# Multi-query attention: the pair normalisation moves from VectorE to GpSimd, the fold of the sums goes, and the head loop is written out

### What is the reference?

```python
D_MODEL, H, DK, DV = (128, 16, 64, 64)
x = _layernorm(x)                       # x is (1, 2048, 128)
q = (x @ Wq + bq).reshape(B, S, H, DK)
k = x @ Wk + bk
v = x @ Wv + bv
scores = jnp.einsum('bshd,btd->bhst', q, k) / np.sqrt(DK).astype(x.dtype)
w = jax.nn.softmax(scores, axis=-1)
out = jnp.einsum('bhst,btd->bshd', w, v).reshape(B, S, H * DV)
return out @ Wo + bo
```

### Which lines change?

POOL no longer adds the two halves of a head's sums into one (`fold`). PE instead multiplies both halves with the one-hot weights and accumulates them in PSUM: 8 multiplications of 128x128 for 4. The multiply of `osum` by `share` leaves DVE and is done by POOL, between the third and the fourth of a head's 7 additions, in the same four heads of a group. The loop of 3 turns is written out on every engine, with constants in all waits.

```diff
-        def attention(engine, head):
+        def attention(head):
             for c in range(GROUP):
                 head(0, c)
-            with engine.Fori(0, NB - 1) as turn:
+            for turn in range(NB - 1):
                 for c in range(GROUP, GROUP + HEADS):
                     head(turn, c)
             for c in range(GROUP, 2 * GROUP):
                 head(NB - 1, c)
...
         def _(pool):
-            def fold(turn, c):
-                pool.wait_ge(pool_acc, turn * (HEADS * ADDS) + (c + 1) * ADDS)
-                nc.gpsimd.tensor_tensor(acc[:, c % 2, 0, :], acc[:, c % 2, 0, :], acc[:, c % 2, 1, :],
-                                        ALU.add).then_inc(folded, 1)
+            def normalise_pair(group, parity, k):
+
+                pool.wait_ge(share_in, group * 32 + 32)
+                pool.wait_ge(o_added, group * GROUP + 2 * k + 2)
+                nc.gpsimd.tensor_tensor(osum[:, parity, k, :], share[:, k, :], osum[:, parity, k, :],
+                                        ALU.mult).then_inc(normed, 1)
...
                 if follow(turn, c):
-                    sum_probabilities(turn, c, range(1, ADDS + 1))
-                    fold(turn, c)
+                    sum_probabilities(turn, c, range(1, 4))
+                    if c >= GROUP and 2 <= c % GROUP < 2 + PAIRS:
+                        normalise_pair(turn * 2 + c // GROUP - 1, (c // GROUP - 1) % 2, c % GROUP - 2)
+                    sum_probabilities(turn, c, range(4, ADDS + 1))
...
         def _(dve):
-            def normalise_pair(group, parity, k):
-
-                dve.wait_ge(share_in, group * 32 + 32)
-                dve.wait_ge(o_added, group * GROUP + 2 * k + 2)
-                V.tensor_tensor(osum[:, parity, k, :], share[:, k, :], osum[:, parity, k, :],
-                                ALU.mult).then_inc(normed, 1)
...
-                if c >= GROUP and 2 <= i < 2 + PAIRS:
-                    normalise_pair(earlier_group, parity, i - 2)
...
         def _(pe):
             def denominators(turn, c):
-                pe.wait_ge(folded, turn * HEADS + c + 1)
-                sum_columns(c, [acc[:, c % 2, 0, :]])
+                pe.wait_ge(pool_acc, turn * (HEADS * ADDS) + (c + 1) * ADDS)
+                sum_columns(c, [acc[:, c % 2, a, :] for a in range(2)])
```

More of the change, by code:

```diff
@@ L192, in build @@
          gt_psum, act1_ready, hid_ready, down_psum, down_added, kp_psum, khh_ready, kh_ready, kl_ready, vp_psum, v_copied, v_ready,
-         bo_added, q_psum, qh_ready, ql_ready, st_ready, p_ready, pv_done, pool_acc, folded, mx_ready, mx_free,
+         bo_added, q_psum, qh_ready, ql_ready, st_ready, p_ready, pv_done, pool_acc, mx_ready, mx_free,
          rowmax_ready, max_out, o_copied, o_added, den_psum, den_added, rden_ready, rden_out,
@@ L202, in build @@
             down_psum down_added kp_psum khh_ready kh_ready kl_ready vp_psum v_copied v_ready bo_added q_psum qh_ready ql_ready
-            st_ready p_ready pv_done pool_acc folded mx_ready mx_free rowmax_ready max_out o_copied o_added
+            st_ready p_ready pv_done pool_acc mx_ready mx_free rowmax_ready max_out o_copied o_added
             den_psum den_added rden_ready rden_out share_in spread shifted normed pj_psum ot_ready tp_psum wo_added
@@ L378, in _ @@
                 swap_keys(b, 1)
-            attention(sp, head)
+            attention(head)
             for b in range(NB):
@@ L555, in head @@
                 if follow(turn, c):
-                    sum_probabilities(turn, c, range(1, ADDS + 1))
-                    fold(turn, c)
+                    sum_probabilities(turn, c, range(1, 4))
+                    if c >= GROUP and 2 <= c % GROUP < 2 + PAIRS:
+                        normalise_pair(turn * 2 + c // GROUP - 1, (c // GROUP - 1) % 2, c % GROUP - 2)
+                    sum_probabilities(turn, c, range(4, ADDS + 1))
                 else:
                     sum_probabilities(turn, c, range(1, SUMMED + 1))
-            attention(pool, head)
+            attention(head)
             for b in range(NB - 1):
@@ L743, in _ @@
             place_max(0, 0, 1)
-            attention(act, head)
+            attention(head)
             save_output(0, ALL - 1)
@@ L1139, in _ @@
             dve.wait_ge(bo_added, 1)
-            attention(dve, head)
+            attention(head)
             last_group = ALL // GROUP - 1
@@ L1589, in _ @@
                 max_pair(0, 1, i)
-            attention(pe, head)
+            attention(head)
             last_group = ALL // GROUP - 1
```

### What does the profiler show before the change?

The page is one execution under the profiler, slowest core; times in us unless marked ns, Lnnn a source line. Parts: engine busy times, 40 slices in busy tenths (PEclk is TensorE's granted clock), DMA queues, the critical chain, the costliest instruction groups (busy, mean ns, idle before and its releaser), DMA issues.

```text
span 1712.6 us, 31797 instructions
## 1 busy us (share of the span) xinstructions
PE 1551.2 (91%) x11432; PEld 700.0 (41%) x11432; DVE 1106.5 (65%) x1610; ACT 950.9 (56%) x1149; POOL 1334.2 (78%) x703
## 2 busy tenths in 40 slices
PE   3899998999799999999998899999899998999988
PEld 2798875666223322332332233233223322333336
DVE  6995556556766667666756676676666667677712
ACT  4000103223477676667766776676677676677752
POOL 5894232111499999999999999999899999999991
PEclk8999998999799999999999999999999999999999
DMA  2101110000101121111112111201211121111100
GB/s 79 38 22 29 40 42 10 19 25 6 28 13 13 16 38 18 16 16 38 13 13 43 13 16 17 41 14 13 40 14 16 17 41 15 15 28 24 16 4 25
DMA packets 61099, 40.54 MB, mean 24 GB/s; under 512 B 28720, under 2 KB 56080, under 8 KB 60944
## 3 DMA queue, kind: packets, MB, share of 16 engines
q1 hardware_dynamic: 60512, 38.30, 13.3%
q10 hardware_dynamic: 432, 0.21, 0.1%
HBM read 25.19 MB, written 4.37 MB: 17 GB/s over the span
## 4 chain that ended last, share of the span: by engine, by line
PE 47%; DVE 22%; DMA 19%; issue 6%; ACT 4%; POOL 1%; DVEq 0%; SPq 0%; ACTq 0%; POOLq 0%
PE ps L1448 14%; DMA minus_max<-maxima 11%; DVE cmax L1032 10%; DMA maxima<-m 8%; PE ps L1389 5%; PE ps L1435 4%; PE ps L1311 3%; DVE qlow L1045 3%; ACT ps L679 3%; DVE osum L1053 2%; PE ps L1261 2%; PE ps L1203 2%; PE ps L1482 2%; PE ps L1468 1%; PE ps L1318 1%
## 5 line engine op out<-in xcount | busy, mean ns | idle before, releaser
L529 POOL TENSOR_TENSOR acc<-acc,pr 128x1024 f32<-128x1024 f32 x382 | 909.3, 2380 | 62.2 <-ACT pr L669 27.5
L1032 DVE TENSOR_REDUCE cmax<-ps 128x1 f32<-128x1024 f32 x512 | 626.3, 1224 | 332.4 <-PE ps L1435 328.1
L669 ACT ACTIVATE pr<-ps 128x1024 f32<-128x1024 f32 x512 | 499.2, 1021 | 221.2 <-PE ps L1411 208.8
L1448 PE MATMUL ps<-pr,vt 128*64 128x512 f32 x2048 | 495.9, 604 | 22.8 <-DVE osum L1053 15.4
L679 ACT ACTIVATE ps<-minus_max 128x1024 f32<-128x1024 f16 x256 | 263.1, 1028 | 134.7 <-DMA minus_max<-maxima 127.9
L1389 PE MATMUL ps<-qhh,khl 64*128 64x512 f16 x1024 | 307.4, 378 | 31.4 <-ACT ps L679 25.2
L1389 PE MATMUL ps<-qhh,klh 64*128 64x512 f16 x1024 | 303.2, 378 | 0.0
L1435 PE MATMUL ps<-khh,qhh 64*128 64x512 f16 x1024 | 205.8, 397 | 33.5 <-DVE cmax L1032 33.0
L1448 PEld LDWEIGHTS ps<-pr,vt 128*64 128x64 f32 x2048 | 127.0, 136 | 252.4 <-issue 176.8
L1389 PE MATMUL ps<-qlow,klh 64*128 64x512 f16 x512 | 193.5, 378 | 0.0
L1389 PE MATMUL ps<-qlow,khl 64*128 64x512 f16 x512 | 193.5, 378 | 0.0
(11 more groups left out here) (183 smaller groups left out, 1919.1 us busy)
## 6 DMA issues: line engine op xcount, KB each, us to landing
minus_max<-maxima SPq DMA_DIRECT2D x64, 128.0 KB, 4.3
share<-inverses SPq DMA_DIRECT2D x14, 512.0 KB, 5.9
qhh<-qhh SPq DMA_DIRECT2D x64, 64.0 KB, 1.9
qlow<-qlow SPq DMA_DIRECT2D x64, 64.0 KB, 1.9
scratch<-ukk SPq DMA_DIRECT2D x32, 96.0 KB, 2.0
sub<-scratch SPq DMA_DIRECT2D x64, 48.0 KB, 1.9
ew<-in_ew SPq DMA_DIRECT2D x24, 128.0 KB, 2.2
x<-in_x SPq DMA_DIRECT2D x4, 256.0 KB, 5.1
```

The source lines that it names most:

```text
L529: nc.gpsimd.tensor_tensor(acc[:, c % 2, :, :], first, pr[:, j, :, :], ALU.add).then_inc(pool_acc, 1)
L669: nc.scalar.activation(pr[:, j, :, :], ps[:, 2 * (j % 2):2 * (j % 2) + 2, :], ACT.Exp).then_inc(p_ready, 1)
L1032: V.tensor_reduce(cmax[:, c % 2, i // 2, i % 2:i % 2 + 1], ps[:, at:at + 2, :].rearrange("p b c -> p (b c)"), AX.X, ALU.max).then_inc(mx_f ...
L1448: last = mm(ps[DK * a:DK * (a + 1), OB, :], vt[:, t, :], pr[:, t // 2, a, :], start=(t < 2), stop=(t >= KT - 2))
```

### What were the times without the change?

| what | value |
|---|---|
| median of 3 runs | 1704.1 us (1697.01 to 1704.28) |
| the profiled execution, its own time | 1714.35 us |
| its span | 1712.6 us |
| busy, share of the span: PE | 1551.2 us, 91% |
| DVE | 1106.5 us, 65% |
| ACT | 950.9 us, 56% |
| POOL | 1334.2 us, 78% |
| 382 + 64 additions of 128x1024 on POOL (L529) | 909.3 + 150.7 us |
| 28 normalising multiplies on DVE (L1073), min/median/max | 679/2058/2829 ns |

### What did the forecast say?

The prediction took a loop through several engines, with the row maxima's 8 us through DRAM, as the bound; 1704 - 7 (multiplies) - 7 (loop) + 6 (denominators) = 1696, less perhaps 3 for lighter POOL: 1693 us, range 1677 to 1707.

### Did it help?

Run time went down by 0.98%.

The changed kernel took 1684.59 us (median of 7 runs, 1679.27 to 1691.08) against 1701.07 us before (1697.01 to 1704.28): 16.5 us less, ratio 0.9902, 95% interval 0.9881 to 0.9922. A second comparison gave 1676.34 against 1695.33 us, ratio 0.9891 (0.9867 to 0.9915).

A forecast was written before the change was run, and what follows sets the result against it.

The forecast's parts named there:

- GpSimd is busy but seldom last, so the 44 us it wins are idle time: Attention stage: POOL, without folds but with the multiplies, wins some 44 us, nearly all idle; perhaps 3 us gain.
- The loop's turns cost about 7 us: Attention loop: writing it out removes the 2.64 us gap at its turns; two returns and the exit, about 7 us.
- The multiplies on VectorE cost 1 us a group, 7 us: DVE behind the row maximum: about one in four of 28 multiplies shows on the chain; removal gains 7 us.
- The doubled denominator step costs 6 us: PE at a head's end: 0.36 us doubles in 63 heads, 23 us of work, a quarter counted, 6 us.
- A head waits for its maxima through DRAM: Between heads: the row maxima take about 8 us through DRAM, only then can ACT and PE open the next head.

### Why was the prediction right in its direction and too small?

Forecast was a gain of 11 us (1704 to 1693 us); measured were 16.5 us (1701.07 to 1684.59 us, ratio 0.9902). The main cause of the gain is that GpSimd, the busiest engine of the attention stage after TensorE, was relieved of the fold (its last addition of a head, the two halves of the sums into one, 1.27 us): only then can the written-out loop and the moved multiplies pay. Putting the fold back into the changed kernel makes it 1728.56 us against 1702.42 us before, ratio 1.0154, and ACT then waits 81.0 us for GpSimd where it waits 5.5 us in the changed kernel. That the direction came out is in part luck: every term of the forecast had another size than measured, some larger and some smaller, and the parts do not add up.

- *GpSimd is busy but seldom last, so the 44 us it wins are idle time.* This step failed, and its gain stood in the forecast with 3 us. It rested on ACT's 7.4 us of waits for GpSimd in 1000 us, read as ample room. But GpSimd is last at the end of the attention. Before, TensorE stopped there for 5.91 us until GpSimd's last additions were through (5.32 us in the profile that the prediction read); in the changed kernel it does not stop. From TensorE's last multiplication with the values to the end of the kernel it is 50.8 us before and 42.7 us after, 8.1 us less. In all five profiles without the fold that stretch is 42.7 to 43.1 us long, in all six with it 48.6 to 54.8 us.

  Within a head GpSimd had little room too. The kernel before's GpSimd in a written-out head ahead of the loop (start, us; the lone 1.27 us is the fold):

```profile
496.01 14.86 POOL L529 TENSOR_TENSOR acc<-acc,pr 128x1024 f32<-128x1024 f32 x6
510.94 1.27 POOL L534 TENSOR_TENSOR acc<-acc 128x512 f32<-128x512 f32 x1
512.17 2.36 POOL L529 TENSOR_TENSOR acc<-pr 128x1024 f32<-128x1024 f32 x1
514.67 14.84 POOL L529 TENSOR_TENSOR acc<-acc,pr 128x1024 f32<-128x1024 f32 x6
```

  From 496.01 to 514.67 us it is 18.66 us, while a head lasted 18.69 us on average in that stretch (18.27 us in the later profile). The changed kernel in its second profile has gaps:

```profile
496.37 14.87 POOL L529 TENSOR_TENSOR acc<-acc,pr 128x1024 f32<-128x1024 f32 x6 [0.27 <-ACT pr L673]
511.20 2.35 POOL L529 TENSOR_TENSOR acc<-pr 128x1024 f32<-128x1024 f32 x1
513.90 14.87 POOL L529 TENSOR_TENSOR acc<-acc,pr 128x1024 f32<-128x1024 f32 x6 [0.35 <-ACT pr L673]
```

  and 17.53 us from 496.37 to 513.90 us. Inside the loop GpSimd's unbroken head was shorter, 18.27 us against heads of 18.79 us on average, because its additions follow each other every 2.43 us there and every 2.50 us written out. That reserve goes when the loop is written out, unless the fold goes too.

- *The loop's turns cost about 7 us.* Their size in the kernel before was right: 2.5 and 4.6 us in the trace that was read, 2.5 and 2.3 us in the later one. What taking them away brings was not: alone it gave ratios of 0.9968 and 1.0049. In the second of these the 48 heads gained 3.9 us, but GpSimd had fallen 12 us behind ACT, and the kernel lost more than that in the last heads and at the end, where TensorE stopped for 9.91 us. In the changed kernel, putting the loop back costs the whole gain (1.0029 against 0.9891 and 0.9902), 16 us of it in the two heads at the turns, 26.18 and 27.69 us long.

- *The multiplies on VectorE cost 1 us a group, 7 us.* Too small by a factor of three: with the fold gone and the loop written out, putting them back on VectorE cost 22.4 us (1698.76 against 1676.34 us on one chip). The median one took 2.48 us instead of 0.83 us at best and delayed the next maximum, so that TensorE stood for 1.15 us. The prediction had a piece of 1.12 us on the chain and an issue gap of 1.59 us behind it. The instruction there is one multiply of 2.78 us, which covers both:

```profile
973.07 2.78 DVE L1073 TENSOR_TENSOR osum<-share,osum 128x512 f32<-128x512 f32 x1
```

  With fold and loop in place the move brought nothing (ratio 1.0027): then GpSimd, with 7 additions, the fold and the multiply in four of eight heads, pays what VectorE saves, and TensorE's stop at the end grows to 9.46 us.

- *The doubled denominator step costs 6 us.* Probably too much: the step grew by 0.21 us, not by 0.36 us. The one head of a group that TensorE sets went from 20.21 to 20.53 us, 2 us in seven groups. What it costs in the other heads was not measured by itself.

- *A head waits for its maxima through DRAM.* Right: in the changed kernel these two transfers are 11% and 8% of the chain that ended last. The chips differ in them (3.04 us from write to read against 3.25 us), and the kernel before differs in its time (1695 to 1715 us); that the one makes the other is likely, but not shown.

The three parts of the change were each taken as if the others stood still. Measured against the kernel before, the parts alone are 0.997 to 1.005, 1.009 and 1.003, and together 0.990.

### What carries over to other kernels?

Look at the period of every engine in a steady stretch, gaps included, beside the period of the stage: an engine that works unbroken has no room, even if hardly anybody is recorded as waiting for it. Its lag grows until a buffer's reuse stops the others (15.3 us here), or until the stage ends and the next step has to wait for it (5.9 to 9.9 us here). Where parts of a change relieve and load the same engine, time them together and by putting one back at a time: alone, not one of these three parts brought more than 0.3%, and one cost 0.9%. A short VectorE operation on two SBUF tiles beside a GpSimd that never rests costs the wait for GpSimd's running instruction (the multiply took 2.48 us for 0.68 us), and that wait belongs into its price.

### What did the runs show of the hardware that was not expected?

- TensorE stops for 2.4 to 3.2 us at a loop's turn, and in the two looped kernels with the doubled denominator step (504 more TensorE instructions in the program) a second time, for 1.9 to 2.7 us. After the stops its multiplications take 0.63 us instead of 0.38 us for a while, in some turns: the head at the turn then takes up to 27.8 instead of 18.9 us.
- A VectorE multiply of two SBUF tiles beside GpSimd's additions takes 0.68 to 2.89 us, while an operation with an operand in PSUM stays at 0.69 us. In the two kernels looked at, 54 of 56 ended 0.55 us behind the GpSimd addition that ran when they began. The median rises from 1.71 us to 2.48 us in the written-out kernel without the fold, where the multiply nearly always begins 0.4 or 0.8 us into an addition.
- GpSimd's additions of 2.36 us follow each other every 2.43 us inside the loop and every 2.50 us where the same code is written out, in all eleven profiles. No run shows why.
- Doubling the number of small multiplications of a denominator step raised their time from 0.36 to 0.57 us, not to 0.72 us.
